# Corner of the halo: copied from the patch in SBUF in place of loaded from memory

**Profiler page.** How to read it: one execution, slowest core, us unless ns; L and a number is a source line. 1 busy time by engine, 2 the same in 40 slices (tenths; PEclk the granted TensorE clock), 3 DMA queues, 4 the chain that set the end, 5 groups by cost and what they waited for, 6 DMA issues and landing times.

```text
span 1280.1 us, 18192 instructions; the slowest of 8 cores (1256.1 to 1280.1 us)
## 1 busy us (share of the span) xinstructions
PE 1012.6 (79%) x6364; PEld 741.1 (58%) x6364; DVE 997.8 (78%) x2055; ACT 721.4 (56%) x756; POOL 560.7 (44%) x534
## 2 busy tenths in 40 slices
PE   3766666666666667667667999999999999999867
PEld 1322232232332223223327998999999999999834
DVE  6876877677777777777785777778888889989896
ACT  3555655555555555565555555556666666666535
POOL 6777877777878778787860000000000000000065
PEclk9888998888899888997998999999999999999989
DMA  6999999999999999999978798886666666667367
GB/s 177 324 309 318 321 317 302 308 298 311 311 307 308 299 309 314 311 317 303 330 275 241 234 265 248 258 271 220 223 223 224 224 223 224 225 222 242 117 232 307
DMA packets 110505, 345.44 MB, mean 270 GB/s; under 512 B 35728, under 2 KB 55376, under 8 KB 102224
## 3 DMA queue, kind: packets, MB, share of 16 engines
q1 hardware_dynamic: 97760, 338.66, 81.0%
q0 software_dynamic: 8192, 4.81, 1.8%
q10 hardware_dynamic: 4464, 0.83, 0.3%
HBM read 228.56 MB, written 115.61 MB: 269 GB/s over the span
## 4 chain that ended last, share of the span: by engine, by line
PE 45%; DMA 39%; DVE 5%; POOL 5%; ACT 3%; issue 3%; SPq 1%; ACTq 0%; POOLq 0%; DVEq 0%
PE psum L490 32%; DMA taps_x_kept_then_mixture<-in_x 31%; PE psum L458 11%; DMA n_conv_then_y_then_x_own<-conv_scratch 6%; POOL taps_x_kept_then_mixture L547 5%; ACT n_conv_then_y_then_x_own L610 1%; DMA taps_x_kept_then_mixture<-in_x_last_col 1%; ACT n_conv_then_y_then_x_own L629 1%; DVE taps_x_kept_then_mixture L866 1%; DVE psum L864 1%; DVE taps_x_kept_then_mixture L826 1%; PE psum L510 0%; PE psum L522 0%; DVE stats L800 0%; ACT taps_x_kept_then_mixture L590 0%
## 5 line engine op out<-in xcount | busy, mean ns | idle before, releaser
L458 PE MATMUL psum<-taps_x_kept_then_mixture 128*64 128x392 f32 x2048 | 427.2, 566 | 215.5 <-POOL taps_x_kept_then_mixture L547 122.5
L490 PE MATMUL psum<-xperts_projection_linear,n_conv_then_y_then_x_own 128*128 128x196 f32 x3136 | 525.7, 330 | 13.0 <-ACT n_conv_then_y_then_x_own L629 12.8
L490 PEld LDWEIGHTS psum<-xperts_projection_linear,n_conv_then_y_then_x_own 128*128 128x128 f32 x3136 | 520.8, 190 | 17.7 <-ACT n_conv_then_y_then_x_own L629 12.4
L458 PEld LDWEIGHTS psum<-taps_x_kept_then_mixture 128*64 128x64 f32 x2048 | 183.1, 155 | 422.0 <-issue 335.1
L547 POOL COPY taps_x_kept_then_mixture<-taps_x_kept_then_mixture 16x1344 f32<-16x1344 f32 x128 | 320.0, 2500 | 122.7 <-DMA taps_x_kept_then_mixture<-in_x 121.5
L714 DVE COPY taps_x_kept_then_mixture<-taps_x_kept_then_mixture 32x2688 f32<-32x2688 f32 x128 | 203.7, 1592 | 149.7 <-DMA taps_x_kept_then_mixture<-in_x 149.5
L590 ACT ACTIVATE taps_x_kept_then_mixture<-taps_x_kept_then_mixture 16x1344 f32<-16x1344 f32 x128 | 169.2, 1322 | 208.9 <-DMA taps_x_kept_then_mixture<-in_x 208.7
L752 DVE BATCH_NORM_STATS2 ept_and_stats_then_x_own<-n_conv_then_y_then_x_own 128x6 f32<-128x392 f32 x512 | 252.3, 555 | 11.5 <-ACT n_conv_then_y_then_x_own L610 7.6
L573 POOL TENSOR_TENSOR ept_and_stats_then_x_own<-ept_and_stats_then_x_own,affine 128x1568 f32<-128x1568 f32 (+2 forms) x5 | 14.2, 2862 | 559.6 <-DVE shift_rest L853 559.6
L629 ACT ACTIVATE n_conv_then_y_then_x_own<-n_conv_then_y_then_x_own,affine 128x1024 f32<-128x1024 f32 (+1 forms) x198 | 232.2, 1220 | 20.6 <-DMA n_conv_then_y_then_x_own<-conv_scratch 20.4
L610 ACT ACTIVATE n_conv_then_y_then_x_own<-psum 128x1568 f32<-128x1568 f32 x128 | 188.7, 1475 | 44.1 <-PE psum L458 37.5
(11 more groups left out here) (112 smaller groups left out, 426.2 us busy)
## 6 DMA issues: line engine op xcount, KB each, us to landing
taps_x_kept_then_mixture<-in_x SPq DMA_DIRECT2D x128, 784.0 KB, 13.8
conv_scratch<-n_conv_then_y_then_x_own SPq DMA_DIRECT2D x128, 688.0 KB, 13.7
n_conv_then_y_then_x_own<-conv_scratch SPq DMA_DIRECT2D x85, 1024.0 KB, 6.6
n_conv_then_y_then_x_own<-conv_of_last_columns SPq DMA_DIRECT2D x12, 1024.0 KB, 5.7
out<-taps_x_kept_then_mixture SPq DMA_DIRECT2D x15, 784.0 KB, 3.8
conv_of_last_columns<-taps_x_kept_then_mixture SPq DMA_DIRECT2D x11, 768.0 KB, 10.6
ept_and_stats_then_x_own<-in_x_own SPq DMA_DIRECT2D x7, 784.0 KB, 6.6
taps_x_kept_then_mixture<-in_x POOLq DMA_DIRECT2D x256, 18.0 KB, 6.5
```

Of the source, the lines that this page charges most:

```text
L458: done = nc.tensor.matmul(psum[p % 2][h * POS:(h + 1) * POS, j * BANK:j * BANK + SUB], taps_at[:, block % 2, 2 * (p % BLOCK_PAIRS) + h, :] ...
L490: done = nc.tensor.matmul(unit_psum(u)[:, t, 0:COLUMNS], y[:, u % CV_SLOTS, g, t * P:(t + 1) * P], weights[:, g, :], start=g == 0, stop=g ...
```

**Starting point.**

| | us |
|---|---|
| median of 3 runs | 1271.64 (1263.36 to 1274.07) |
| profiled execution, own time | 1281.88 |
| its span (slowest core) | 1280.1 |
| spans of the 8 cores | 1256.1 to 1280.1 |

**Task.**

```python
# x: (32, 256, 56, 56) float32
y = conv_general_dilated(x, dw_w, padding=((1, 1), (1, 1)), feature_group_count=256)   # depthwise, 3x3
y = relu(batchnorm(y, bn1_scale, bn1_bias))            # statistics over images and pixels
q = einsum('nchw,dc->ndhw', y, proj_w) + proj_b        # D = 64
weights = softmax(-abs(gamma) * dist2(q, prototypes))  # 4 experts
expert_out = einsum('nchw,eoc->neohw', y, expert_w)
mixed = einsum('neohw,nehw->nohw', expert_out, weights)
out = relu(batchnorm(mixed, bn2_scale, bn2_bias) + x)
```

**Patch.** The two corner transfers of a pair have a new source, the 4 partitions of the patch already in the same SBUF buffer, and they wait for that patch to land. GpSimd issues them ahead of its own copy of the same pair, two pairs ahead, where before it issued them four pairs ahead, after its copy of the kept columns. Their number, destination and size are the same: 2 a pair, 18 KB each.

```diff
-        def load_corner(queue, p):
+        def copy_corner(queue, p):
 
             s = p % X_SLOTS
+            queue.wait_ge(patch_in[s], 16 * (p // X_SLOTS + 1))
             for h in range(2):
                 queue.dma_start(x_rows[CORNER_AT:QUAD:CORNER_STEP, s, h * GRID:(h + 1) * GRID - 1, 0:GRID_ROW - N],
-                             x[p, CORNER_FROM:len(TOP), h].rearrange("o (y q) -> o y q", q=GRID_ROW)[:, 1:, N:]
+                             x_rows[BASE_AT + CORNER_FROM:BASE_AT + len(TOP), s, h * GRID + 1:(h + 1) * GRID, N:]
                              ).then_inc(corner_in[s], 16)
...
-            for p in range(X_SLOTS):
-                wait_cleared(pool, p)
-                load_corner(pool, p)
             pool.wait_ge(ident_ready, 1)
             for p in range(AHEAD):
+                wait_cleared(pool, p)
+                copy_corner(pool, p)
                 copy_below(p)
                 pool.wait_ge(below_copied_pool, p + 1)
             for p in range(PAIRS):
                 if p + AHEAD < PAIRS:
+                    wait_cleared(pool, p + AHEAD)
+                    copy_corner(pool, p + AHEAD)
                     copy_below(p + AHEAD)
                     pool.wait_ge(below_copied_pool, p + AHEAD + 1)
                 pool.wait_ge(conv_kept, p + 1)
                 nc.gpsimd.tensor_copy(kept_columns(p)[:, 0], stage[:, p % STAGE_SLOTS, SENT:COLS]).then_inc(kept_copied, 1)
-                if p + X_SLOTS < PAIRS:
-                    load_corner(pool, p + X_SLOTS)
```

**After the run.** Slower: a run takes 2.3% more time than it did.

The changed kernel takes 1299.53 us (median of 4 runs, 1297.69 to 1304.01) where the kernel before takes 1272.86 us beside it (1263.36 to 1280.21). The ratio is 1.0226, with a 95% interval of 1.0186 to 1.0267: slower by 2.3%.

What follows compares the result with a forecast made beforehand. Latency round the four patch buffers and DMA throughput were taken to hold the first stage together. 1272 us plus 26 of unabsorbed waiting minus 6 of saved traffic gave about 1290 us, range 1258 to 1340.

Steps and rivals of the forecast that it cites:

- 1272 + 26 - 6: Whole kernel: time before, plus first-stage waiting left after absorption, minus memory traffic saved; about 1290 us.
- Before, the corner arrives long before it is needed, since it is sent four pairs ahead: First stage, kernel before: the corner's early issue was taken to leave ample slack; no size given.
- The corner is complete about 6.7 us after the patch, and TensorE starts 4.1 us later a turn: First stage: 0.58 us issue plus 6.1 us landing, against GpSimd's copy of 2.62; 32 turns make 130 us.
- Four fifths of 130 us are absorbed, which leaves 26 us: First stage's four-buffer loop: patches' 12.34 us are mostly queueing, so fewer transfers in flight give most of the delay back.
- The traffic saved counts for 5 to 8 us: First stage: 36 KB a pair of about 1.53 MB, 2.3%, no longer read from memory; 14 us at full effect.
- The other side: First stage: DMA's 97% is a throughput bound, only saved reads count, about 1260 us; faster by over 1% had 0.16.

**Why the prediction was right, and where its terms were not.**

**Outcome.** The prediction was 1290 us (1272 + 26 - 6 is 1292), slower by about 1.4%, in a range of 1258 to 1340; measured were 1299.5 us, 2.3% slower. The direction and the wait that sets it hold. Two terms of the sum were too small, in opposite ways; the corner's slack and latency were misjudged; and TensorE's clock was not in the sum.

**The main cause.** The corner (the 4 corner positions of a pair, which come by two small transfers) is sent too late. Its transfer takes 6.4 us from issue to landing, and in the changed kernel it starts only when the patch has landed and GpSimd's turn two pairs ahead has come. TensorE waited 146.5 us for it between 100 and 600 us of the profile, where before it waited 2.6 us for any transfer and some 155 us for GpSimd and ScalarE. With the source put back to memory and all else as changed the kernel took 1309.8 us, 3.0% above the kernel before; so the loss is one of time and not of the source.

**"Before, the corner arrives long before it is needed, since it is sent four pairs ahead": wrong.** It landed only 2.0 to 2.8 us (medians of the cores) before TensorE started its pair. It was issued 9.7 to 10.3 us before that start, which is two pairs, since GpSimd's program reaches the issue only after a copy that waits for a later patch. So the change took little from its lead, and what it took was all the slack there was.

**"The corner is complete about 6.7 us after the patch, and TensorE starts 4.1 us later a turn": mis-sized.** The wait is right. The corner was complete 8.1 to 8.3 us after its patch, and TensorE started 8.5 to 8.8 us after it where it had started after 3.05, about 5.6 us later. The 6.7 us had one issue of 0.58 us in it; there are two, and they took 0.80 us each on the mean, beside a landing of 6.4 us.

**"Four fifths of 130 us are absorbed, which leaves 26 us": mis-sized, and one loop was missed.** The loop over the four patch buffers (load, copy, TensorE, next load) does give back, since a patch's landing time fell from 13.8 to 8.5 us. But the prediction looked only at that loop. The corner's issue had also moved in GpSimd's program, from behind the kept columns of the pair four back to behind those of the pair three back. So TensorE, ScalarE's read-out (1.49 us), GpSimd's copy (0.34), its issue (0.57), the transfer (7.31) and TensorE again form a loop of three pairs. It has no queue of large transfers that could get shorter, and its 14.7 us, 4.91 a pair, are about the stage's own pace. With the corner from memory at the new place but no wait for the patch, the kernel took 1283.8 us against 1271.3 us, 1.1% more, which is the lead alone; with the wait as well it was 3.0%, so the wait for the patch is the larger part. The move in time thus costs 35 us by the medians (1309.8 less 1274.6) and 39 by the ratio, and not 26. That four fifths was near is luck: it stood on too small a latency and on one loop of two. The strongest sign of the lead's loop is the changed kernel with GpSimd's own copy, 1.30 us, put ahead of the corner: 53 us more, where 1.30 us on every third of 128 pairs makes 55, though some 10 of the 53 are slower matmuls.

**"The traffic saved counts for 5 to 8 us": too small.** With the corner early and its source in SBUF the kernel took 1259.9 us against 1274.6, 15 us less (12 by the ratio), about the whole saving of 14 us that the prediction had set as full effect. That run puts zeros in the corner positions and not pixels, and what this alone does was not tested. With the corner late the gain was 10 us (1299.5 against 1309.8), whose two ratios, 1.0226 (1.0186 to 1.0267) and 1.0304 (1.0267 to 1.0341), meet at the ends of their intervals, so that this smaller gain is only just beyond the noise. So +35 and -10 stand where +26 and -6 were forecast, and the misses partly cancel.

**The other side.** That the DMA engines' 97% is a bound on throughput, so that only the saved reads count, fits the kernel before: leaving the corner out gave 1252.5 us, and changing its source alone 1259.9. It did not save the change, since with the corner late the engines fell to 0.90 busy; the stage had become bound by latency.

**TensorE's clock: put at nothing, and most of the added time shows there.** In the first stage the granted clock went from 0.90 to 0.85, and its matmuls there from 427.2 to 444.6 us busy on the slowest cores. A matmul takes 493 ns at the median, at the upper of the two levels (2.4 GHz), and 916 at the most, at the lower (1.2 GHz). TensorE's idle time stayed about the same in sum (215.5 and 219.0 us) but now came in fewer and longer pieces, up to 5.9 us ahead of a pair where it had been up to 3.9. The pairs that ran longer were those behind the longer waits. In the changed kernel:

```profile
302.30 2.85 PE L459 MATMUL psum<-taps_x_kept_then_mixture 128*64 128x392 f32 x16
...
308.45 5.50 PE L459 MATMUL psum<-taps_x_kept_then_mixture 128*64 128x392 f32 x16 [3.29 <-DMA taps_x_kept_then_mixture<-taps_x_kept_then_mixture]
```

On the mean of the eight cores, of 112 pairs (the 9th to the 120th) 31 took over 4 us before and 38 after. The wait ahead of such a pair was 3.6 us on the mean after, against 0.6 ahead of the others, and 34 of the 38 had just waited for a transfer, in nearly every case the corner. So the slower matmuls stand in the very loops that hold the stage. Over the stage matmuls are busy 22 us longer and the stage is 28 us longer. The late corner is what changed, but how much it would cost at an unchanged clock was not isolated: TensorE would then have waited for the corner for some of those 22 us, so as an estimate they are the most that the clock accounts for. The clock was lower still, 0.80, in the run with GpSimd's own copy ahead of the corner, where TensorE waited 170.6 us for the corner between 100 and 600 us.

**What to carry to other kernels.**

A small transfer on the path costs its landing time and not its bytes: here 6.4 us for 18 KB, and it should be sent where something else hides it. Read its slack from the trace, from landing to first use, and not from the index in the program: four pairs ahead by index was 2.0 to 2.8 us of slack here. When a transfer is moved, follow every loop that it joins, by the buffers and by how far ahead its issuer runs. Here the loop through a queue of large transfers gave latency back, and the one without it gave little; as an estimate, the price of the latter is the added time divided by the pairs (or tiles) in the loop, times all of them. Look also at how TensorE's idle time is distributed, and not only at its sum: longer waits came with a lower clock here. To save memory traffic where the DMA engines are full was worth about its share of the stage, but only with the new source there as early as the old one.

**What the runs showed of the hardware.**

**The landing time of the small transfer was the same from memory and from SBUF, and hardly fell with the load.** It was 6.4 us at the median from either, with the DMA engines 0.96 or 0.90 busy, while the 784 KB patches went from 13.9 to 8.6 us; at 0.83 busy, in the run with GpSimd's own copy ahead of the corner, it was 6.2 us. The Trainium skill, "DMA: Bandwidth & Descriptors", section "Anatomy of one DMA", gives about 2.0 us plus bytes over 436 GB/s for a transfer issued by GpSimd, an estimate of 2.04 us for 18 KB. The shortest in the changed kernel, 2.2 us, agrees; the median among busy engines is three times that, and the measurement decides.

**GpSimd's copy takes twice as long beside VectorE's.** These are GpSimd's groups between 100 and 600 us, before and then after (busy us, mean ns, and idle time before with what ended it):

```profile
L547 POOL COPY taps_x_kept_then_mixture<-taps_x_kept_then_mixture 16x1344 f32<-16x1344 f32 x98 | 252.4, 2575 | 100.9 <-DMA taps_x_kept_then_mixture<-in_x 100.1
L316 POOL DMA_DIRECT2D taps_x_kept_then_mixture<-in_x x194 | 114.1, 592 | 1.4 <-issue 1.4
L563 POOL COPY taps_x_kept_then_mixture<-n_conv_then_y_then_x_own 128x192 f32<-128x192 f32 x73 | 25.1, 344 | 4.4
```

```profile
L317 POOL DMA_DIRECT2D taps_x_kept_then_mixture<-taps_x_kept_then_mixture x188 | 150.0, 802 | 74.2 <-DMA taps_x_kept_then_mixture<-in_x 64.9 <-issue 9.3
L548 POOL COPY taps_x_kept_then_mixture<-taps_x_kept_then_mixture 16x1344 f32<-16x1344 f32 x95 | 137.3, 1446 | 4.1
L565 POOL COPY taps_x_kept_then_mixture<-n_conv_then_y_then_x_own 128x192 f32<-128x192 f32 x73 | 54.9, 751 | 49.8 <-ACT n_conv_then_y_then_x_own L610 47.2
```

Before, both copies start on the same patch, VectorE's first, and GpSimd's takes 2575 ns. After, the corner's issues come between, and the same copy takes 1446 ns; what it no longer waits for is paid by the issues (592 to 802 ns) and by the copy of the kept columns (344 to 751). The Trainium skill, "SBUF — State Buffer", section "Who interferes with whom", says that such a copy of VectorE and any GpSimd instruction can lock each other out of a shared pair of ports for a whole instruction, in the modes in which the copy uses both of VectorE's port pairs; the two durations agree with it, though no run here took VectorE's copy away. In its section "SBUF: two separate sides" it advises issuing from ScalarE or SyncE so that descriptors don't wait for that lock. With ScalarE in GpSimd's place as the corner's issuer, an issue did take 0.69 us where GpSimd's took up to 1.96, and yet the kernel took 1370.6 us against 1299.5, since ScalarE's turn for a pair comes once TensorE has done the pair two back, where GpSimd's comes after the pair three back.
